# Reordering the side work of a delta-rule loop: key projections, key norms, feed-forward pairs and a spike copy

**Profile.** How to read it: one execution, slowest core, us unless ns; L and a number is a source line. 1 busy time by engine, 2 the same in 40 slices (tenths; PEclk the granted TensorE clock), 3 DMA queues, 4 the chain that set the end, 5 groups by cost and what they waited for, 6 DMA issues and landing times. The chain is left out here.

```text
span 2485.4 us, 76614 instructions
## 1 busy us (share of the span) xinstructions
PE 1938.5 (78%) x33175; PEld 1347.5 (54%) x33175; DVE 1511.6 (61%) x3258; ACT 1008.5 (41%) x2026; POOL 756.1 (30%) x825
## 2 busy tenths in 40 slices
PE   7999989899768680588898888888888669646664
PEld 4656666666556440155665665655556466434553
DVE  4656566666563358486877678696857134683334
ACT  3544444444322270346464645556444313212222
POOL 0101111111116450254453434363533101106662
PEclk9989898999759885689999999999989755557776
DMA  4000000000021210100000000000000020001114
GB/s 175 11 2 10 10 10 3 5 2 2 19 74 43 64 51 5 42 4 12 8 11 8 12 8 16 12 8 3 8 3 8 1 105 2 16 20 44 43 45 123
DMA packets 42511, 64.95 MB, mean 26 GB/s; under 512 B 5988, under 2 KB 27244, under 8 KB 41412
## 3 DMA queue, kind: packets, MB, share of 16 engines
q1 hardware_dynamic: 35140, 45.62, 5.6%
q0 software_dynamic: 7040, 14.43, 2.1%
HBM read 41.22 MB, written 18.81 MB: 24 GB/s over the span
## 5 line engine op out<-in xcount | busy, mean ns | idle before, releaser
L2760 POOL TENSOR_TENSOR delta_scaled_beta_k<-delta_scaled_beta_k,delta_decays 128x256 f32<-128x256 f32 x160 | 148.6, 950 | 192.7 <-PE bank L2329 192.7
L2889 DVE COPY_PREDICATED delta_neg_a_and_p_t<-delta_level_int,bank 128x512 f32<-128x512 uint8 x192 | 163.8, 922 | 27.7 <-PE bank L2329 22.6
L308 PE MATMUL bank<-attn_w_value_out,attn_z_self_t 128*64 128x512 f32 x512 | 144.5, 679 | 40.5 <-DVE attn_cross_attended_t L720 36.4
L697 POOL TENSOR_TENSOR attn_probs<-attn_probs,attn_row_sum 128x512 f32<-128x512 f32 x64 | 65.4, 1042 | 360.6 <-DVE attn_row_sum L779 360.6
L599 ACT ACTIVATE attn_probs_t<-bank 128x512 f32<-128x512 f32 x128 | 71.5, 597 | 198.9 <-PE bank L407 198.9
L2329 PE MATMUL bank<-weights_sb,delta_scaled_beta_k 64*64 64x64 f32 x6144 | 120.0, 226 | 38.1 <-POOL delta_scaled_beta_k L2760 14.8
L2557 ACT ACTIVATE delta_two_less_ax<-bank 128x512 f32<-128x512 f32 x160 | 86.3, 599 | 146.3 <-PE bank L2350 144.9
L2926 DVE STREAM_TRANSPOSE delta_inverse_t<-delta_inverse 64x512 f32<-64x512 f32 (+1 forms) x192 | 135.4, 705 | 13.3 <-ACT delta_inverse L2563 11.6
L2329 PEld LDWEIGHTS bank<-weights_sb,delta_scaled_beta_k 64*64 64x64 f32 x6144 | 107.4, 140 | 61.5 <-issue 58.8
L299 PE MATMUL bank<-attn_z_self_t,weights_sb 128*128 128x256 f32 x512 | 127.8, 389 | 6.7 <-ACT attn_cross_keys L579 3.1
L764 DVE TENSOR_REDUCE attn_row_max<-bank 128x8 f32<-128x512 f32 x128 | 82.5, 686 | 52.9 <-PE bank L377 28.2
(11 more groups left out here) (540 smaller groups left out, 4789.6 us busy)
## 6 DMA issues: line engine op xcount, KB each, us to landing
weights_sb<-in_w_moe_dram SPq DMA_DIRECT2D x1, 4352.0 KB, 15.2
z_rows<-moe_z_all SPq DMA_DIRECT2D x16, 256.0 KB, 2.4
weights_sb<-moe_outs SPq DMA_DIRECT2D x8, 512.0 KB, 7.2
weights_sb<-in_w_delta_dram SPq DMA_DIRECT2D x1, 2816.0 KB, 9.6
weights_sb<-in_ctx_tok_dram SPq DMA_DIRECT2D x8, 264.0 KB, 6.2
attn_x_channels<-in_x_dram SPq DMA_DIRECT2D x8, 256.0 KB, 3.0
weights_sb<-in_w_self_dram SPq DMA_DIRECT2D x2, 1024.0 KB, 8.2
attn_ctx_channels<-in_ctxT_dram SPq DMA_DIRECT2D x8, 256.0 KB, 2.6
```

What stands on the lines that cost most here:

```text
L308: last = pe.matmul(out_[64 * hh:64 * hh + 64, :], zA[:, g % 2, 64 * b:64 * b + 64], vo[:, hh, 512 * half:512 * half + 512], start=True, st ...
L2760: pool.tensor_tensor(r_[:, :, 0, :], r_[:, :, 0, :], a_[:, :, 1, 0:1].to_broadcast([128, T // (2 * c), c]), ALU.mult)\
L2889: last = dve.copy_predicated(second(AP[:, eo, hps(P), :, :, :].rearrange("p h b i n -> p (h b i) n"), c), m_, two[eo][:, :].rearrange("p ( ...
```

**Starting point.**

- median of three runs: 2480.93 us
- the profiled execution: 2487.2 us, its span 2485.4 us
- busy share of the span: TensorE, VectorE, ScalarE, GpSimd: 78%, 61%, 41%, 30%
- one pass of the loop, window 1384 to 1498 us: 114.0 us
- TensorE, VectorE, ScalarE, GpSimd busy in it: 99.89, 83.83, 59.49, 49.33 us
- granted TensorE clock in it: 0.94 of full
- the same in the window 1436 to 1450 us: 0.76 of full

**Reference program.**

```python
q, k, v = heads(h @ Wq), heads(h @ Wk), heads(h @ Wv)          # 8 heads of 64
q = q / (norm(q) + 1e-6);  k = k / (norm(k) + 1e-6)
drive = heads(h @ Wspike)
alpha_base = heads(silu(h @ Wau + bau) @ Wad + bad)
def step(s, t):                                                # one token
    mem = 0.9 * mem + drive[t]; spike = mem > 0.5; mem = mem - 0.5 * spike
    alpha = sigmoid(alpha_base[t] + asp * spike)               # 1 where no spike
    beta = sigmoid(h @ Wbeta + bbeta + sum(spike * bsp)) * active
    s = s * alpha
    s = s + (beta * k[t])[..., None] * (v[t] - k[t] @ s)
    return q[t] @ s
y = scan(step)
y = y * rsqrt(mean(y * y) + 1e-6) * head_norm_w                # per head
y = x + (y @ Wo) * gate
z = rms(y) * ff_norm_w
y = y + (silu(z @ Wff1) * (z @ Wff3)) @ Wff2
```

**Modification.** In `FILLS`, on TensorE and on ScalarE the projections of keys 2 and 3 go ahead of the sums of squares 2 and 3. In the last two levels TensorE's feed-forward pairs, the spreading of the key norms (`f_bk`) and the core's pieces are interleaved one by one instead of two by two; ScalarE and VectorE follow (`w_out(it, 5)` is split, `values(it, 0)` comes earlier, `turned(it, 4, 0)` and `(4, 1)` are moved). `f_kr(it + 1, 2, 3)` goes behind `o`. On VectorE the second pair of decays (`f_al`) goes ahead of `t_y`, and `turned(it, 2, 0)` behind the scalings; on ScalarE `t_rstd` goes behind the two reads of level 2. On GpSimd the copy of the spike bytes to floats goes ahead of `reset` and `z_tok`. No instruction's shape or operands change.

```diff
--- before.py
+++ after.py
@@ -2033,8 +2033,9 @@
                     if 0 <= g < NG:
                         FILLS.extend((kind, g, j) for j in (js or (0,)))
                 has("k", it + 1, 0, 1)
-                has("ss", it - 1, 0, 1, 2, 3)
+                has("ss", it - 1, 0, 1)
                 has("k", it + 1, 2, 3)
+                has("ss", it - 1, 2, 3)
                 has("q", it + 1, 0, 1)
                 has("cb", it + 1)
                 has("wo", it - 1)
@@ -2409,12 +2410,12 @@
                             t_ss(it - 1, 0, 1)
                         if core:
                             products(it, 0, 1)
+                        if front:
+                            f_kq("k", it + 1, 2, 3)
+                        if core:
+                            products(it, 1, 0)
                         if tail:
                             t_ss(it - 1, 2, 3)
-                        if core:
-                            products(it, 1, 0)
-                        if front:
-                            f_kq("k", it + 1, 2, 3)
                         if core:
                             products(it, 1, 1)
                         if front:
@@ -2473,40 +2474,42 @@
                             xw(it, 4, 0)
                         if tail:
                             t_ff(it - 1, 1)
+                        if core:
+                            xw(it, 4, 1)
+                            products(it, 5, 1)
                         if front:
                             f_bk(it + 1, 0, 1)
                         if core:
-                            xw(it, 4, 1)
-                            products(it, 5, 1)
+                            ax(it, 5, 0)
                         if tail:
                             t_ff(it - 1, 2)
+                        if core:
+                            ax(it, 5, 1)
                         if front:
                             f_bk(it + 1, 2, 3)
                         if core:
-                            ax(it, 5, 0)
-                            ax(it, 5, 1)
+                            values(it, 0)
                         if tail:
                             t_ff(it - 1, 3)
+                        if core:
+                            xw(it, 5, 0)
                         if ahead:
                             f_au(it + 2)
                         if core:
-                            values(it, 0)
-                            xw(it, 5, 0)
+                            values(it, 1)
                         if tail:
                             t_dn(it - 1)
                         if core:
-                            values(it, 1)
                             xw(it, 5, 1)
                         if front:
                             f_kr(it + 1, 0, 1)
                         if core:
                             y(it, 0)
                             y(it, 1)
+                            o(it, 0)
+                            o(it, 1)
                         if front:
                             f_kr(it + 1, 2, 3)
-                        if core:
-                            o(it, 0)
-                            o(it, 1)
 
                 @block.scalar
                 def _(act):
@@ -2685,11 +2689,11 @@
                         if core:
                             x_out(it, 1, 1)
                             w_out(it, 2)
+                            x_out(it, 2, 0)
+                            x_out(it, 2, 1)
                         if tail:
                             t_rstd(it - 1)
                         if core:
-                            x_out(it, 2, 0)
-                            x_out(it, 2, 1)
                             w_out(it, 3)
                             x_out(it, 3, 0)
                         if front:
@@ -2712,24 +2716,26 @@
                             t_silu(it - 1, 1)
                         if core:
                             x_out(it, 4, 1)
+                            w_out(it, 5, 0, 1)
                         if tail:
                             t_silu(it - 1, 2)
                         if core:
-                            w_out(it, 5)
+                            w_out(it, 5, 2, 3)
+                            values(it, 0)
                         if tail:
                             t_silu(it - 1, 3)
+                        if core:
+                            x_out(it, 5, 0)
                         if ahead:
                             f_au(it + 2)
                         act.preload_act_table(ACT.Sigmoid)
                         if front:
                             f_beta(it + 1)
                         if core:
-                            values(it, 0)
-                            x_out(it, 5, 0)
+                            values(it, 1)
                         if front:
                             f_alpha(it + 1, 0, 1)
                         if core:
-                            values(it, 1)
                             x_out(it, 5, 1)
                         if front:
                             f_alpha(it + 1, 2, 3)
@@ -2855,12 +2861,12 @@
                             scale_decay(it, 3, 1)
                             scale_k(it, 4, 0)
                             scale_k(it, 4, 1)
+                        if 1 <= it + 2 < NG:
+                            spikes(it + 2)
                         if front:
                             reset(it + 1)
                         if core:
                             z_tok(it)
-                        if 1 <= it + 2 < NG:
-                            spikes(it + 2)
 
                 @block.vector
                 def _(dve):
@@ -3066,22 +3072,23 @@
                         if front:
                             f_al(it + 1, 0)
                             f_al(it + 1, 1)
-                        if tail:
-                            t_y(it - 1)
                         if core:
                             masked(it, 4, 0)
                             scale(it, 3, 0)
                             scale(it, 3, 1)
-                            turned(it, 2, 0)
                         if front:
                             f_al(it + 1, 2)
                             f_al(it + 1, 3)
                         if tail:
-                            t_z(it - 1)
+                            t_y(it - 1)
                         if core:
                             masked(it, 4, 1)
                             scale(it, 3, 2)
                             scale(it, 3, 3)
+                            turned(it, 2, 0)
+                        if tail:
+                            t_z(it - 1)
+                        if core:
                             turned(it, 2, 1)
                             masked(it, 5, 0)
                             scale(it, 4, 0)
@@ -3095,19 +3102,19 @@
                             t_hidden(it - 1, 0)
                         if core:
                             masked(it, 6, 0)
+                            turned(it, 4, 0)
                         if tail:
                             t_hidden(it - 1, 1)
+                        if core:
+                            masked(it, 6, 1)
                         if front:
                             f_bk(it + 1, 0, 1)
                         if core:
-                            turned(it, 4, 0)
-                            masked(it, 6, 1)
+                            turned(it, 4, 1)
                         if tail:
                             t_hidden(it - 1, 2)
                         if front:
                             f_bk(it + 1, 2, 3)
-                        if core:
-                            turned(it, 4, 1)
                         if tail:
                             t_hidden(it - 1, 3)
                         if front:
```

**Outcome.** New time over old: 1.0036, so close to no change.

| | before | changed |
|---|---|---|
| median of 19 runs | 2483.74 us (2474.22 to 2490.44) | 2492.84 us (2483.51 to 2499.22) |
| the profiled execution | 2487.2 us, its span 2485.4 us | 2495.06 us, its span 2493.3 us |
| the two in a ratio | | 1.0036, 95% interval 1.0025 to 1.0048 |

The changed kernel is slower by 0.36%, about 9 us. Both were timed again side by side, so the median of before differs a little from the one above.

A forecast was written before the change was run, and what follows sets the result against it. TensorE was taken to bound the loop, busy 99.89 of 114.0 us a pass; gains less the spike copy's cost came to about 2.5 us a pass, 17 us over 7 passes: 2464 us, range 2442 to 2486 us.

The forecast's parts named there:

- The second pair of decays ahead of `t_y` keeps 1 us a pass: TensorE's 2.87 us wait for VectorE's decays: they come about 3 us earlier, the residual later; 1 us kept.
- Keys ahead of the sums keep 0.5 us a pass: Key projections fill TensorE's wait before the second sums of squares, but ScalarE's reads end about 2 us later; 0.5 us kept.
- The 1.30 us: TensorE's wait ahead of the second sums of squares, which the key projections can fill.
- the other wait: TensorE's 1.86 us wait for a bank that ScalarE reads late; the queries were still to wait for a bank.
- The clock was counted on the gain side only: 64 matmuls behind the first 0.87 us wait took 1.84 us, 1.16 us at full clock; counted within the 2.5 us gain.
- a wait of 0.87 us: TensorE's wait for a feed-forward product before a norm pair, and again before the next pair.
- The interleaved last levels give 2.5 us a pass: Core work of over 1 us goes into both 0.87 us feed-forward waits; with faster pieces behind, about 2.5 us in all.
- `f_kr` behind `o` gives 0.5 us back: Moving `f_kr` behind `o` moves a TensorE wait of about 1.3 us; 0.5 us back.
- The spike copy costs 1.5 to 2 us a pass: GpSimd's 3.92 us copy now falls on VectorE's fourth-level scaling and feed-forward product; 1.5 to 2 us taken off the gain.
- Seven passes were counted: About 2.5 us a pass over 7 passes with neighbours on both sides was to give 17 us.
- The strongest way to a slower end: Spike copy holds VectorE 3.3 us while the residual, 3 us late, holds products: 1.5 us or more lost a pass, 2492 us.

**Why the prediction was wrong.**

The forecast was 2464 us, with a range of 2442 to 2486 us, with a chance of 0.68 for faster. The change made the kernel slower by 0.36% (interval 0.25 to 0.48%), 2492.84 us for 2483.74.

**The main cause.** Three of the moves give more away than they bring: `t_y` (the output's sum and norm) behind the second pair of decays on VectorE, the projections of keys 2 and 3 ahead of the sums of squares 2 and 3, and the spike copy ahead of the reset on GpSimd. Each puts a piece on VectorE, ScalarE or GpSimd between TensorE and something it needs, or gathers its waits into a longer one; together they cost 0.81%. The rest of the change, interleaving the last levels with the late `f_kr`, gains 0.45%: with the three put back the kernel runs at 0.9955 of before. Put back one at a time in the changed kernel, the keys are worth 0.29%, the copy 0.25% and `t_y` 0.12%, the last less than the intervals can tell from nothing; moved alone on the kernel before, `t_y` costs 0.18%, the copy 0.16% and the keys 0.09%, the last not told from nothing. So the three as a whole are shown, and their order of size is not.

Point by point:

- **The second pair of decays ahead of `t_y` keeps 1 us a pass: wrong, in the sign.** The chain was seen (the sum of `t_y`, the residual on GpSimd, the key scaling behind it, the level-3 products), but it was booked as a smaller gain, where in the trace it is a loss of 1.6 us a pass (30.2 for 28.6 us from the decays to the feed-forward). TensorE's waits in that stretch grew by about 1 us a pass, from 5.5 to 6.4 us; the rest is slower matmuls. The waits for the decays fell from 14.3 us in the whole loop to nothing, and those of the level products for the key scaling grew from 14.8 to 40.7 us. In one pass, 2.87 us for the decays became 3.39 us at the products just ahead, and 1.50 us more stand ahead of the level-4 products for 0.65 before. With this move alone on the kernel before it was 0.18% slower. With only the residual moved behind the key scaling of the same level in the changed kernel, the stretch is 27.5 us and the ratio falls from 1.0036 to 0.9966, which shows the chain; it gives back more than the change lost there, as the residual stood ahead of that scaling before the change too.
- **Keys ahead of the sums keep 0.5 us a pass: wrong, in the sign.** The 1.30 us were filled as forecast. But the forecast left the other wait at its size, and it came as one of 2.85 us ahead of the spike count, since ScalarE reads the late sums and makes the first inverse before it frees the bank. The stretch from a pass's first product to its first inverse product grew by 1.1 us, though the waits in it are 4.3 us a pass before and 4.4 us changed: what grew is the time of the matmuls. The count took 2.60 to 3.17 us in the six passes with the long wait, for 1.95 us at full clock. Putting the order back in the changed kernel saved 0.29%; on the kernel before alone it cost 0.09%, which the interval does not tell from nothing.
- **The clock was counted on the gain side only.** The forecast added the slow pieces behind a wait of 0.87 us to the gain. It did not ask whether a longer wait would form elsewhere and slow what follows. Behind the wait of 2.85 us the granted clock was 0.67 of full; behind that of 3.39 us it was 0.50, but behind the 2.87 us of before it had been 0.51, so the larger part of the new loss is at the spike count. The Trainium skill, TensorE: Matmul & The Clock Gate, section "What's actually happening", says that activity releases a throttle and the engine is at 1.2 GHz after idling. The trace agrees, with 0.50 of full behind the wait of 3.39 us.
- **The interleaved last levels give 2.5 us a pass: right in the mechanism, too large.** With the three other parts back the stretch from the first feed-forward matmul to the next pass is 41.4 us for 43.2 in the usual pass of before, 1.8 us, or for 44.2 with its one long pass counted, 2.8 us; both include the late `f_kr`. The whole gain was 0.45% or 11 us, where the forecast had 3 us a pass for the two, 21 us over its seven passes.
- **`f_kr` behind `o` gives 0.5 us back: misread, and not shown by itself.** The wait of about 1.3 us that it was to move stands ahead of one of the six passes of the kernel before; ahead of the other five it is 0.34 us:

```profile
...
1385.50 2.09 PE L2317 MATMUL bank<-weights_sb,delta_scaled_beta_k 64*64 64x64 f32 x127 [1.26 <-ACT delta_two_less_ax L2651]
...
1499.22 1.26 PE L2317 MATMUL bank<-weights_sb,delta_scaled_beta_k 64*64 64x64 f32 x69 [0.34 <-ACT delta_two_less_ax L2651]
...
```

  In the changed kernel it is gone, and waits of 0.4 to 1.2 us a pass, 0.8 us in the mean where it was 0.5 us, stand between the down projection and the next pass. It was not run alone.
- **The spike copy costs 1.5 to 2 us a pass: right in the mechanism and in the trace, too large in the time.** The scaling pair beside it took 4.60 us for 1.27 to 1.29. Putting the copy back in the changed kernel took 1.9 us off the stretch from the feed-forward to the next pass, but 0.25% off the whole, about 6 us or 1 us a pass. In the passes of the changed kernel where the copy starts first, the scaling beside it ends 0.55 us behind the copy's end. The Trainium skill, SBUF — State Buffer, section "SBUF: two separate sides", says that a VectorE operation with two SBUF inputs and a GpSimd operation that reads SBUF lock each other out for a whole instruction. The trace agrees, as the pair ends within 1.2 us of the copy's end (1469.09 and 1467.94), and the product with one input in PSUM took 0.69 us beside the copy and alone.
- **Seven passes were counted, and it is six** that have a group ahead and a group behind. At 2.5 us each that is 15 us and not 17, which changes nothing in the outcome.
- **The strongest way to a slower end was named**, the copy together with the late residual, at 2492 us, and it had only 0.18. Both parts cost, as the runs show, but that 2492 us came out is in part luck: the exchange of the keys, which it did not name, costs too, and the interleaving gives back 0.45%. Its halves were written down as delays of 3.3 and 3 us, and the sum that went into the forecast took off 1.5 to 2 us for the copy and let the late residual only shrink a gain.

**What to carry to other kernels.**

An in-order engine passes a delay on to pieces that have no need of it: before moving a piece later, list what stands behind its consumer on every other engine, and move the consumer too. Here one piece moved on GpSimd was worth 0.70% in the changed kernel. When waits of TensorE are to be filled, look at where they go: two short ones in a stretch (1.30 and 1.86 us) were cheaper than one of 2.85 us, because of the clock behind it: the spike count was slow in two of seven passes behind the first and in all six passes with the second (four of six with the exchange made alone on the kernel before). And a bulk copy on GpSimd goes beside idle time of VectorE or beside operations that read PSUM (0.69 us beside the copy as alone), not beside those with two inputs in SBUF; no transpose ran beside it in any of these runs.

**What was not expected of the hardware.**

The lockout by the copy is large for its kind: two scalings with a busy time of 1.27 us took 4.60 us beside a copy of 3.95 us (128x2048 bytes to floats), and 5.06 us with the copy moved alone, when the copy itself took 4.48 us in place of 3.92. The cost of the same wait of TensorE differs by pass: behind 2.85 us the spike count took 1.95 us in some passes and 3.54 us in others of one run (the kernel before with the exchange alone), so the mean over passes, and not one pass, is what such a wait costs.
